# Exchanging the two indices of a product pair in a grouped long convolution

**Trace summary.** One profiled execution on the slowest core, in us unless ns is written; L12 is line 12 of the kernel. 1 busy time (PEld: TensorE's weight loads), 2 busy tenths in 40 slices (PEclk: granted clock), 3 DMA queues, 4 the chain that ended last, 5 costly groups with the idle time before them and its releaser, 6 DMA issues. The chain is left out here.

```text
span 700.8 us, 8557 instructions; the slowest of 8 cores (694.9 to 700.8 us)
## 1 busy us (share of the span) xinstructions
PE 569.0 (81%) x3222; PEld 379.0 (54%) x3222; DVE 611.5 (87%) x839; ACT 303.4 (43%) x358; POOL 313.7 (45%) x191
## 2 busy tenths in 40 slices
PE   2873988888888888888399998897978579878875
PEld 1541866666666666666256743343434345556552
DVE  1788699999999999999798549999999999999952
ACT  2672322322223322221243312235456459899950
POOL 0476977877777777772010000026556630200200
PEclk9997899999999999999799999999999859999978
DMA  7734110111001011000200510000000100000000
GB/s 194 231 102 135 31 30 31 32 44 30 31 30 31 30 40 36 31 15 1 75 1 1 114 67 0 0 1 1 0 1 4 58 0 2 2 1 3 1 17 15
DMA packets 14541, 25.74 MB, mean 37 GB/s; under 512 B 2466, under 2 KB 2850, under 8 KB 14500
## 3 DMA queue, kind: packets, MB, share of 16 engines
q1 hardware_dynamic: 14500, 25.19, 12.1%
HBM read 24.66 MB, written 0.52 MB: 36 GB/s over the span
## 5 line engine op out<-in xcount | busy, mean ns | idle before, releaser
L554 PE MATMUL psum<-sb_kv_high,sb_toeplitz_high 128*128 128x512 f32 x320 | 130.2, 407 | 42.6 <-DVE sb_kv_low L567 42.4
L833 PE MATMUL psum<-sb_region_d,sb_work 128*128 128x512 f32 x256 | 125.3, 620 | 6.4 <-DVE sb_work L1125 4.6
L606 DVE TENSOR_REDUCE sb_region_a<-sb_region_c 128x256 f32<-128x2048 f32 x31 | 128.4, 4143 | 0.0
L554 PE MATMUL psum<-sb_kv_low,sb_toeplitz_high 128*128 128x512 f32 x320 | 127.4, 398 | 0.0
L554 PE MATMUL psum<-sb_kv_high,sb_toeplitz_low 128*128 128x512 f32 x320 | 127.1, 397 | 0.0
L468 POOL TENSOR_TENSOR sb_region_c<-sb_region_a,sb_region_b 128x2048 f32<-128x2048 f32 x31 | 119.9, 3867 | 4.3
L554 PEld LDWEIGHTS psum<-sb_kv_high,sb_toeplitz_high 128*128 128x128 f32 x320 | 61.5, 192 | 67.2 <-issue 43.6
L495 ACT CAST sb_toeplitz_high<-sb_toeplitz 128x512 fp32r<-128x512 f32 x32 | 19.8, 619 | 179.1 <-PE psum L554 172.7
L1623 DVE TENSOR_SCALAR_CACHE_REDUCE sb_work<-psum,sb_small 128x1024 f32<-128x1024 f32 x64 | 79.7, 1276 | 1.2 <-ACT sb_region_b L1879 0.6
L601 DVE TENSOR_TENSOR sb_region_c<-psum,sb_region_b 128x2048 f32<-128x2048 f32 x31 | 71.1, 2292 | 6.5 <-PE psum L554 3.4
L833 PEld LDWEIGHTS psum<-sb_region_d,sb_work 128*128 128x128 f32 x256 | 46.2, 197 | 48.7 <-issue 48.7
(11 more groups left out here) (225 smaller groups left out, 889.3 us busy)
## 6 DMA issues: line engine op xcount, KB each, us to landing
sb_toeplitz<-k_toeplitz SPq DMA_DIRECT2D x32, 256.0 KB, 2.7
sb_x<-x SPq DMA_DIRECT2D x4, 1024.0 KB, 11.7
sb_region_c<-ctx SPq DMA_DIRECT2D x16, 256.0 KB, 6.3
sb_region_d<-L_xattn_Wkv SPq DMA_DIRECT2D x1, 2048.0 KB, 9.5
sb_keys<-L_ffn_weight SPq DMA_DIRECT2D x1, 1024.0 KB, 7.9
sb_x<-L_ffn_expert_w SPq DMA_DIRECT2D x1, 1024.0 KB
sb_x<-L_xattn_Wq SPq DMA_DIRECT2D x1, 1024.0 KB
sb_region_b<-L_xattn_Wp SPq DMA_DIRECT2D x1, 1024.0 KB, 5.8
```

The costliest lines, as they stand in the source:

```text
L554: last = nc.tensor.matmul(m.psum[:, NC * u + lc, :], weights[:, u, block_of], rows[:, u, chunk], start=(mc == 0 and n == 0), stop=(mc == l ...
L606: nc.vector.tensor_reduce(out[:, :, g, :], four(m.z).transpose([0, 1, 3, 2]), AX.X, ALU.add).then_inc(mixed, 1)
L833: last = nc.tensor.matmul(out[:, u, :], m.ctx_stage[:, u, c * P:(c + 1) * P], m.w_kv[:, c, column:column + D], start=(c == 0), stop=(c == ...
```

**Old kernel.**

| what | value |
|---|---|
| time, median of 3 runs | 704.18 us (702.14 to 705.96) |
| span of the profiled execution, slowest core | 700.8 us |
| PE busy | 569.0 us (81%) |
| DVE busy | 611.5 us (87%) |
| ACT busy | 303.4 us (43%) |
| POOL busy | 313.7 us (45%) |
| DVE busy from 130 to 162 us, inside the convolution | 31.58 of 32 us |
| PE busy from 130 to 162 us | 28.05 of 32 us |

**Reference program.**

```python
vr, x1r, x2r = (t.reshape(B, 32, 8, 512) for t in (v, x1, x2))   # x1 and x2 are both the context
kv = vr[:, :, :, None, :] * x2r[:, :, None, :, :]                # pairs (i, j)
y = causal_convolution(kv, k[group])                             # by rfft and irfft in the reference
y = y + kv * skip
out = jnp.einsum('bhijl,bhil->bhjl', y, x1r)                     # sum over i
```

**Patch.** The two inner indices of products, of the gated result and of the views of PSUM are exchanged, from (i, j) to (j, i). The broadcasts of the two factors change places with them, and the sum over i reads its input as it lies in memory, where it read a transposed view. The number of instructions, their shapes and the order on every engine stay.

```diff
--- before.py
+++ after.py
@@ -456,7 +456,7 @@
     WIDE = CHUNK * GW * GW
 
     def four(t):
-        return t.rearrange("p (cb i j) -> p cb i j", cb=CB, i=GW)
+        return t.rearrange("p (cb j i) -> p cb j i", cb=CB, i=GW)
 
     def parts(g):
 
@@ -465,8 +465,8 @@
     def products(engine, g, lo, hi):
         cbs = slice(CHUNK * lo, CHUNK * hi)
         shape = [P, CHUNK * (hi - lo), GW, GW]
-        return engine.tensor_tensor(four(m.kv[:, g % 2, :])[:, cbs], v[:, cbs, g, :].unsqueeze(3).to_broadcast(shape),
-                                    c[:, cbs, g, :].unsqueeze(2).to_broadcast(shape), ALU.mult)
+        return engine.tensor_tensor(four(m.kv[:, g % 2, :])[:, cbs], v[:, cbs, g, :].unsqueeze(2).to_broadcast(shape),
+                                    c[:, cbs, g, :].unsqueeze(3).to_broadcast(shape), ALU.mult)
 
     def ready(g, chunk=NC):
 
@@ -584,12 +584,12 @@
                 dve.wait_ge(mixed, g)
                 for n in range(NC):
                     cbs, chunk = slice(CHUNK * n, CHUNK * (n + 1)), slice(WIDE * n, WIDE * (n + 1))
-                    z = m.z[:, chunk].rearrange("p (cb i j) -> p cb i j", cb=CHUNK, i=GW)
-                    y = m.psum[:, NC * (g % 2) + n, :].rearrange("p (cb i j) -> p cb i j", cb=CHUNK, i=GW)
+                    z = m.z[:, chunk].rearrange("p (cb j i) -> p cb j i", cb=CHUNK, i=GW)
+                    y = m.psum[:, NC * (g % 2) + n, :].rearrange("p (cb j i) -> p cb j i", cb=CHUNK, i=GW)
                     dve.wait_ge(last_conv_done, n + 1)
-                    nc.vector.tensor_tensor(z, y, c[:, cbs, g, :].unsqueeze(3).to_broadcast([P, CHUNK, GW, GW]), ALU.mult).then_inc(last_gated, 1)
+                    nc.vector.tensor_tensor(z, y, c[:, cbs, g, :].unsqueeze(2).to_broadcast([P, CHUNK, GW, GW]), ALU.mult).then_inc(last_gated, 1)
                     dve.wait_ge(last_gated, n + 1)
-                    nc.vector.tensor_reduce(out[:, cbs, g, :], z.transpose([0, 1, 3, 2]), AX.X, ALU.add).then_inc(mixed, 1)
+                    nc.vector.tensor_reduce(out[:, cbs, g, :], z, AX.X, ALU.add).then_inc(mixed, 1)
 
             def gate(g):
                 dve.wait_ge(conv_done, g + 1)
@@ -598,12 +598,12 @@
 
                     dve.wait_ge(mixed, g)
                 y = m.psum[:, NC * (g % 2):NC * (g % 2) + NC, :].rearrange("p c n -> p (c n)")
-                nc.vector.tensor_tensor(four(m.z), four(y), c[:, :, g, :].unsqueeze(3).to_broadcast([P, CB, GW, GW]),
+                nc.vector.tensor_tensor(four(m.z), four(y), c[:, :, g, :].unsqueeze(2).to_broadcast([P, CB, GW, GW]),
                                         ALU.mult).then_inc(gated, 1)
 
             def mix(g):
                 dve.wait_ge(gated, g + 1)
-                nc.vector.tensor_reduce(out[:, :, g, :], four(m.z).transpose([0, 1, 3, 2]), AX.X, ALU.add).then_inc(mixed, 1)
+                nc.vector.tensor_reduce(out[:, :, g, :], four(m.z), AX.X, ALU.add).then_inc(mixed, 1)
 
             start()
             split(1)
```

**Effect.** Change in run time: -3.2%.

After the change the kernel takes 681.0 us (median of 4 runs, 680.48 to 682.5), before it 703.33 us in the same comparison (4 runs, 702.14 to 705.96). The ratio is 0.968, with a 95% interval of 0.964 to 0.972. So it is 22 us faster. Two executions further on fell in a slower state (one of the kernel before at 721.35 us, one of the last experiment at 706.89); the medians of the experiments contain them, the ratios do not.

A forecast was written before the change was run, and what follows sets the result against it. VectorE was taken to bound the convolution at 8.39 us a group, then a queue with GpSimd at 7.75. Saving 30 x 0.64 = 19 us and some 3 us behind the last full group gave 682 us, range 668 to 693.

The forecast's parts named there:

- The sum: Convolution: 7.75 us a group instead of 8.39, 30 x 0.64 = 19 us, plus some 3 us after; 682 us.
- The way to the slower side: Convolution: runs of eight sum no faster, GpSimd's products grow 0.2 us, passed on 30 times: about 710 us; slower 0.02.

The follow-up runs named there:

- the last experiment: The kernel before the change, with VectorE's split replaced by a sum over single elements that reads one operand and omits the subtraction; 695.27 us, ratio 0.989.

**Why the prediction was right.**

**The size of the mix.** The mix, the sum over the eight rows i, took 4.14 us with steps of eight floats. The prediction took 2.28 us for the same sum read as it lies, from another instruction of the kernel that adds 2,048 elements into one result. The mix now takes 2.27 us. With the contiguous sum put in alone, everything else as before, the kernel took 680.63 us, against 681.0 for the whole change and 703.33 without it. That is the main cause of the measured 22.3 us: the strided reading of the sum, 1.87 us in each of 31 groups. The exchanged broadcasts in products and gate brought nothing measurable; they only let the sum read neighbours and still be the right sum.

**How much of it reaches the end.** The mixes lost 58 us, the kernel 22. The prediction said that VectorE's split of a group into high and low parts, GpSimd's products and GpSimd's two splits (of the last chunk and of the Toeplitz matrix) would form one queue of 7.75 us a group, because each reads two operands from SBUF and the two engines take turns at that. A group takes 7.73 us. Three measurements show the queue. In the changed kernel with VectorE's split replaced by an instruction of the same length that reads one operand and leaves out the subtraction, a group takes 6.80 us, GpSimd's products 3.76 instead of 5.07, and the kernel 650.82 us. With VectorE's split shortened by 512 columns, though VectorE idled about 1 us ahead of it, a group takes 7.18 us and the kernel 663.93. And in the changed kernel GpSimd is busy for 226.50 of the 231.81 us between the first and the last multiplication of a full group's result (the gates), for a part of them only waiting its turn inside an instruction.

**What that leaves for TensorE.** The prediction gave 7.0 us a group and 662 us in all as the outcome if the two engines did not take turns. With the one-operand split it was 6.80 us and 650.82. This was the loosest number of the prediction: it divided TensorE's modelled busy time by four groups, and it left out the 3 us behind the last full group. It wasn't part of the sum.

**The tail and the other stages.** Some 3 us were expected behind the last full group: that stretch went from 13.56 to 10.48 us, and the later stages kept their length (357.77 and 358.98 us).

**What the prediction did not see.** It said that VectorE sets the pace before, at 8.39 us a group. VectorE's own work is only 8.15 us of that, the pace of every group from 134 us on. The rest, 7.2 us over thirty groups, came from the first ones: four splits took 2.40 to 5.28 us instead of 1.75, as they sat behind GpSimd's instructions. With the one-operand split in the kernel before, these delays are gone, and the kernel takes 695.27 us, 8 us less. The taking of turns, which the prediction called the next limit, was thus already costing time before the change. The sum came out right all the same, since it subtracted the new pace from the measured old one. So of the 20.0 us between the gates, some 7.2 (251.81 - 244.60) answer to the irregular delays, and 12.8 (244.60 - 231.81) to VectorE's shorter work, up to where the queue takes over. These two shares are worked out from three runs, not measured in one.

**The way to the slower side**, short runs that sum no faster and longer products, did not come. The sum over eight neighbours ran at the speed of one long run, 2,273 and 2,280 ns. The products did grow, by 1.2 us, but through the turns and not through their broadcasts: in the turns they took 5.11 us with the old broadcasts and 5.07 with the new, and beside the one-operand split 3.78 and 3.76.

**What to carry to other kernels.**

Where a sum on VectorE reads floats some elements apart, lay out what is summed so that it reads neighbours: here that took 4.14 us to 2.27 at no cost elsewhere, as the instructions that write the data took as long with either order of the indices. Before counting such a gain in full, add up per round what VectorE and GpSimd do with two operands in SBUF. Here these instructions formed one queue of 7.73 us a group, though neither engine's own instructions add up to more than some 6.4. An instruction that got longer with nothing changed in it is the sign. To tell a wait from a slow instruction, replace the other engine's instruction by one of the same length that reads one operand, and see whether the long one shrinks: here from 5.07 to 3.76 us.

**What the runs showed of the hardware.**

Durations as min/median/max in ns: the long and the short sum and the gate of the kernel before, then the short sum and the gate of the kernel after.

```profile
L606 DVE TENSOR_REDUCE sb_region_a<-sb_region_c x31: 3842/4159/4231, 82.5 to 331.8; 128x256 f32<-128x2048 f32 x31
L592 DVE TENSOR_REDUCE sb_region_a<-sb_region_c x4: 1066/1066/1067, 336.4 to 341.5; 128x64 f32<-128x512 f32 x4
L601 DVE TENSOR_TENSOR sb_region_c<-psum,sb_region_b x31: 2291/2292/2293, 77.7 to 329.5; 128x2048 f32<-128x2048 f32 x31
...
L592 DVE TENSOR_REDUCE sb_region_a<-sb_region_c x4: 686/686/686, 315.5 to 319.5; 128x64 f32<-128x512 f32 x4
L601 DVE TENSOR_TENSOR sb_region_c<-psum,sb_region_b x31: 2291/2292/2293, 78.3 to 310.1; 128x2048 f32<-128x2048 f32 x31
```

- A VectorE sum of 2,048 floats took 4.14 us with steps of 32 bytes (3.84 to 4.23) and 2.27 with neighbours (2.27 to 2.29), and one of 512 floats 1,066 and 686 ns. The Trainium skill, in "SBUF — State Buffer", section "Door 1: The DMA port swizzle", says that SBUF has lines of 16 bytes and that each access which crosses to a new line pays a penalty. The measured direction agrees; no run here shows where between 4 and 32 bytes the cost begins.
- A VectorE instruction with two SBUF operands and one of GpSimd with two exclude each other for their whole length, but for some 0.1 us: a lead of 0.06 us for GpSimd's products cost VectorE 3.5 us (5.28 instead of 1.75). A VectorE sum with one SBUF operand isn't touched: 1.75 us beside GpSimd's instructions. The gate, which reads PSUM and SBUF, took 2,291 to 2,293 ns in all 31 groups, before and after the change.
- An engine's busy time contains the wait for its turn. GpSimd's busy time in the convolution rose by 34 us (192.70 to 226.50) with the same work.
